# A Perceiver kernel without its block of preparation: weight parts made in pieces, the plan of chunks by two small matmuls

## The diff under test

`prepare_stage` is gone, and its work stands at the head of `cross_stage`. ScalarE makes the high part and VectorE the low part of the weights in 14 pieces (four of Wq, four of the key half of Wkv, two of its value half, four of Wout), and TensorE waits for the piece that it needs. The latents of batch 0 are normalised first, those of the other three batches and the pieces of Wout within item 0. The plan is built from two small matmuls and fewer steps on VectorE, and the loops wait for it after item 0. The small loads are issued by ScalarE, the large ones by SyncE in another order. GpSimd zeroes `t.o`. The square root and the reciprocal of the latents' normalisation become Ln and Exp. The raw weights now share their space with the low parts.

```diff
-def prepare_stage(nc, t, sems, args):
...
+    def weight_piece(n):
+
+        if n < 4:
+            (hi, lo), raw, at = t.wq, t.wq_raw, (slice(None), slice(0, KC), slice(n * 256, n * 256 + 256))
+        elif n < 8:
+            (hi, lo), raw, at = t.wkv, t.wkv_raw, (slice(None), slice(0, KC), slice(n * 256 - 1024, n * 256 - 768))
+        elif n < 10:
+            (hi, lo), raw, at = t.wkv, t.wkv_raw, (slice(None), slice(0, KC), slice(n * 512 - 3072, n * 512 - 2560))
+        else:
+            (hi, lo), raw, at = t.wout, t.wout_raw, (slice(None), slice(n * 2 - 20, n * 2 - 18), slice(0, D))
+        return hi[at], lo[at], raw[at]
+
+    key_cols, value_cols = slice(0, H * DH), slice(H * DH, 2 * H * DH)
+
...
+        if before:
+            before()
+        eng.wait_ge(s["plan_done"], 1)
...
 
-        return (t.proj, t.turn[0], t.turn[1])[u % 3] if first else (t.turn[1], t.turn[1], t.proj, t.turn[1])[u]
+        if first and u >= 2:
+            return t.s_ps[1][:, 2 * u - 4:2 * u - 2, :].rearrange("p u n -> p (u n)")
+        return t.turn[u] if first else (t.turn[1], t.turn[1], t.proj, t.turn[1])[u]
...
         def _(sp):
+            rows = args["x"].rearrange("b (t p) d -> p (b t) d", p=P)
+            wkv = args["L0_xattn_Wkv"].rearrange("(k p) n -> p k n", p=P)
+            sp.dma_start(t.mask_cols[:], args["mask_BxS2_bk0"].rearrange("b (c k) -> (b c) k", k=CH)).then_inc(s["mask_loaded"], 16)
+            sp.dma_start(t.x[:, 0:QT, :], rows[:, 0:QT, :]).then_inc(s["first_x_loaded"], 16)
+            sp.dma_start(t.wq_raw[:], args["L0_xattn_Wq"].rearrange("(k p) n -> p k n", p=P)).then_inc(s["wq_loaded"], 16)
+            sp.dma_start(t.wkv_raw[:, :, key_cols], wkv[:, :, key_cols]).then_inc(s["wk_loaded"], 16)
+            sp.dma_start(t.wkv_raw[:, :, value_cols], wkv[:, :, value_cols]).then_inc(s["wv_loaded"], 16)
+            sp.dma_start(t.x[:, QT:TILES, :], rows[:, QT:TILES, :]).then_inc(s["x_loaded"], 16)
+            sp.dma_start(t.wout_raw[:], args["L0_xattn_Wout"].rearrange("(k p) n -> p k n", p=P)).then_inc(s["wout_loaded"], 16)
+
+            sp.wait_ge(s["plan_rows"], 1)
+            sp.dma_start(t.plan_flat[0:1, :].rearrange("p (b c) -> p b c", b=B), t.plan_rows[:]).then_inc(s["plan_moved"], 16)
+            sp.wait_ge(s["plan_done"], 1)
...
                     if kind == "latents":
                         pe.wait_ge(s["q_ready"], 4 * b + 4)
+                    if isinstance(m, int):
+                        pe.wait_ge(s["w_lo"], 8)
                     project_keys(2, kts * P)
                 elif j == 1:
                     pe.wait_ge(s["k_ready"], 4 * m + 3)
+                    if isinstance(m, int):
+                        pe.wait_ge(s["w_lo"], 10)
                     project_values(0, 3 - kts)
...
+            def output_weights():
+                pe.wait_ge(s["w_lo"], 14)
+
+            pe.wait_ge(s["flags_ready"], 2)
+            pe.matmul(t.pv_ps[:, 0, 0:1], t.below[:].rearrange("p b c -> p (b c)"), t.listed[:, NCH:NCH + 1], start=True, stop=True).then_inc(s["flags_ranked"], 1)
+            pe.wait_ge(s["keys_spread"], 1)
+            pe.matmul(t.pv_ps[0:B, 1, 0:NCH + 1], t.row_of[:], t.listed[:], start=True, stop=True).then_inc(s["keys_listed"], 1)
+            pe.wait_ge(s["ident_loaded"], 16)
             turn_tokens(0)
             pe.wait_ge(s["x_ready"], 1)
             for u in range(4):
-                if u == 3:
-                    pe.wait_ge(s["q_ready"], 1)
+                pe.wait_ge(s["w_lo"], u + 1)
                 query(0, u, True)
-            pe.wait_ge(s["q_ready"], 4)
+            pe.wait_ge(s["w_lo"], 5)
             project_keys(0, KB)
+            pe.wait_ge(s["w_lo"], 6)
             pe.wait_ge(s["k_ready"], 1)
             project_keys(1, KB)
-            walk(pe, body)
+            pe.wait_ge(s["q_ready"], 4)
+            pe.wait_ge(s["plan_rows"], 1)
+            walk(pe, body, output_weights)
 
...
+                            weights_hi(range(10, 14))
                 if kind == "half" and not final:
                     query_hi(b + 1, 2, False)
                     query_hi(b + 1, 3, False)
 
+            def first_deviations(tiles, value):
+                act.wait_ge(s["latents_step"], 5 * value - 3)
+                act.activation(t.x_std[:, tiles], t.x_mv[:, tiles, 1], ACT.Ln, bias=t.eps[:]).then_inc(s["latents_step"], 1)
+                act.wait_ge(s["latents_step"], 5 * value - 2)
+                act.activation(t.x_rstd[:, tiles], t.x_std[:, tiles], ACT.Exp, scale=-0.5).then_inc(s["latents_step"], 1)
+
+            def weights_hi(pieces):
+                for n in pieces:
+                    hi, lo, raw = weight_piece(n)
+                    act.activation(hi, raw, ACT.Copy).then_inc(s["w_hi"], 1)
+
             act.preload_act_table_set("natural_log_exp_and_others")
+            key_of = args["first_key"].rearrange("b (c o) -> (b c) o", o=1)
+            act.dma_start(t.ident[:], args["ident"]).then_inc(s["ident_loaded"], 16)
+            act.dma_start(t.key_row[:], args["first_key"].rearrange("(o b) c -> o (b c)", o=1).partition_broadcast(P).rearrange("p o n -> p (o n)")
+                          ).then_inc(s["keys_loaded"], 16)
+            with nc.allow_non_contiguous_dma("a number for each partition"):
+                act.dma_start(t.key_col[:], key_of).then_inc(s["keys_loaded"], 16)
+            act.dma_start(t.iota[:], args["iota"]).then_inc(s["norm_loaded"], 16)
+            for col, name in enumerate(("g1", "b1", "g2", "b2")):
+                with nc.allow_non_contiguous_dma("a vector of the width onto the partitions"):
+                    act.dma_start(t.norm[:, col // 2, (col % 2) * KC:(col % 2 + 1) * KC], args[f"L0_xattn_{name}"].rearrange("(k p) -> p k", p=P)
+                                  ).then_inc(s["norm_loaded"], 16)
+            first_deviations(slice(0, QT), 1)
             deviations(0)
+            act.wait_ge(s["wq_loaded"], 16)
+            weights_hi(range(0, 4))
             tokens_hi(0)
-            for u in range(4):
-                query_hi(0, u, True)
+            act.wait_ge(s["wk_loaded"], 16)
+            weights_hi(range(4, 6))
+            query_hi(0, 0, True)
+            weights_hi(range(6, 8))
+            query_hi(0, 1, True)
+            query_hi(0, 2, True)
+            act.wait_ge(s["wv_loaded"], 16)
+            weights_hi(range(8, 10))
+            query_hi(0, 3, True)
...
+            pool.memset(t.o[:], 0.0).then_inc(s["state_zero"], 1)
             walk(pool, body)
...
+            def weights_lo(pieces):
+                for n in pieces:
+                    hi, lo, raw = weight_piece(n)
+                    dve.wait_ge(s["w_hi"], n + 1)
+                    dve.tensor_tensor(lo, raw, hi.bitcast(F32), ALU.subtract).then_inc(s["w_lo"], 1)
+
+            def latent_moments(tiles, value):
+                for k in tiles:
+                    last = dve.bn_stats(t.x_stats[:, k, :], t.x[:, k, :])
+                last.then_inc(s["latents_step"], 1)
+                dve.wait_ge(s["latents_step"], 5 * value - 4)
+                for k in tiles:
+                    last = dve.bn_aggr(t.x_mv[:, k, :], t.x_stats[:, k, :])
+                last.then_inc(s["latents_step"], 1)
+
+            def latents_normed(tiles, value):
+                dve.wait_ge(s["latents_step"], 5 * value - 1)
+                for k in tiles:
+                    last = dve.tensor_scalar(t.raw[:, 1 + k // QT, k % QT, :], t.x[:, k, :], t.x_mv[:, k, 0:1], t.x_rstd[:, k:k + 1],
+                                             ALU.subtract, ALU.mult)
+                last.then_inc(s["latents_step"], 1)
 
...
+                    if prev is None and j == 1:
+                        dve.wait_ge(s["x_loaded"], 16)
+                        latent_moments(range(QT, TILES), 2)
+                    elif prev is None and j == 4:
+                        latents_normed(range(QT, TILES), 2)
+                    elif prev is None and j in (5, 7):
+                        weights_lo(range(10, 12) if j == 5 else range(12, 14))
...
+            def compare_chunks():
+                dve.wait_ge(s["ident_loaded"], 16)
+                dve.tensor_reduce(t.row_of[:], t.ident[:].rearrange("p (b c) -> p b c", b=B), X_AXIS, ALU.add).then_inc(s["plan_step"], 1)
+                dve.wait_ge(s["keys_loaded"], 32)
+                dve.tensor_scalar(t.below[:].rearrange("p b c -> p (b c)"), t.key_row[:], t.key_col[:], None, ALU.is_ge).then_inc(s["plan_step"], 1)
+                dve.wait_ge(s["flags_ready"], 1)
+                dve.tensor_tensor(t.own_key[:], t.key_col[:], t.listed[:, NCH:NCH + 1], ALU.mult).then_inc(s["plan_step"], 1)
+                dve.wait_ge(s["plan_step"], 2)
+                dve.tensor_tensor(t.below[:], t.below[:], t.row_of[:].unsqueeze(2).broadcast_to([P, B, NCH]), ALU.mult
+                                  ).then_inc(s["flags_ready"], 1)
+
+            def rank_flags():
+                dve.wait_ge(s["flags_ranked"], 1)
```

(114 more changed lines are left out.)

## What the kernel has to compute

```python
# x (4, 256, 256), ctx_1024 (4, 4096, 256), mask (4, 4096)
def _L0_xattn_ref(x, latents, mask, g1, b1, g2, b2, Wq, Wkv, Wout):
    # 16 heads of 64; Wq (256, 1024), Wkv (256, 2048), Wout (1024, 256)
    xn = layer_norm(x, g1, b1)
    ln_lat = layer_norm(latents, g2, b2)
    q = ln_lat @ Wq
    kv = jnp.concatenate([xn, ln_lat], axis=1) @ Wkv
    k, v = jnp.split(kv, 2, axis=-1)
    ...
    weight = jnp.einsum('bhld,bhnd->bhln', q * scale, k * scale)
    weight = jnp.where(full_mask[:, None, None, :], weight, neg)
    weight = jax.nn.softmax(weight.astype(jnp.float32), axis=-1).astype(q.dtype)
    out = jnp.einsum('bhln,bhnd->bhld', weight, v)
    return out.transpose(0, 2, 1, 3).reshape(b, l, heads * dim_head) @ Wout

x = x + _L0_xattn_ref(ctx_1024, _layernorm(x), mask, ...)
x = x + _L0_attn_ref(_layernorm(x), L0_attn_Qw, L0_attn_Kw, L0_attn_Vw)
x = x + _L0_ffn_ref(_layernorm(x), ...)          # two layers
```

## Baseline

| | |
|---|---|
| median of 3 runs | 1147.8 us (1145.19 to 1147.82) |
| the profiled execution: its own time, its span | 1153.08 us, 1151.3 us |
| mean granted TensorE clock over the span | 0.963 of full speed |
| TensorE matmul busy (PE) | 1035.8 us, 90% |
| VectorE busy (DVE) | 841.9 us, 73% |
| ScalarE busy (ACT) | 647.5 us, 56% |
| GpSimd busy (POOL) | 219.9 us, 19% |

### Profiler output for the unedited kernel

One profiled execution on the slowest core, in us unless ns is written; L12 is line 12 of the kernel. 1 busy time (PEld: TensorE's weight loads), 2 busy tenths in 40 slices (PEclk: granted clock), 3 DMA queues, 4 the chain that ended last, 5 costly groups with the idle time before them and its releaser, 6 DMA issues. The chain is left out here.

```text
span 1151.3 us, 25457 instructions
## 1 busy us (share of the span) xinstructions
PE 1035.8 (90%) x8612; PEld 959.3 (83%) x8613; DVE 841.9 (73%) x3038; ACT 647.5 (56%) x1491; POOL 219.9 (19%) x259
## 2 busy tenths in 40 slices
PE   0499999999899999899999998667999999999977
PEld 0489999989899989899989997556788899889876
DVE  8487777777577777577776765776978879889642
ACT  3265666565455655456564554334757677767742
POOL 1011111111011110111111110850004313263222
PEclk9999999999899999899999998888989999999997
DMA  5000000000000000000000000700001000010001
GB/s 185 11 11 12 2 9 1 11 3 11 13 3 0 11 3 11 13 2 0 11 12 1 3 1 2 209 5 1 2 1 43 15 1 20 20 55 2 2 1 37
DMA packets 28753, 21.66 MB, mean 19 GB/s; under 512 B 13328, under 2 KB 26468, under 8 KB 28392
## 3 DMA queue, kind: packets, MB, share of 16 engines
q1 hardware_dynamic: 28648, 20.29, 5.9%
HBM read 19.17 MB, written 1.05 MB: 18 GB/s over the span
## 5 line engine op out<-in xcount | busy, mean ns | idle before, releaser
L332 PEld LDWEIGHTS pv_ps<-v,pt 128*128 128x128 f32 x1792 | 214.4, 192 | 8.1 <-issue 3.2
L332 PE MATMUL pv_ps<-v,pt 128*128 128x65 f32 x1792 | 214.9, 272 | 1.8 <-DVE o L675 1.7
L653 DVE CUSTOM_DVE_ANT_0 s_sb<-s_ps,pen,mstate 128x256 f32<-128x256 f32 (+1 forms) x512 | 199.9, 447 | 17.7 <-issue 13.2
L486 ACT ACTIVATE probs<-s_sb,mbias 128x256 f32<-128x256 f32 (+1 forms) x512 | 203.1, 469 | 0.0
L570 POOL TENSOR_TENSOR o<-o,alpha 128x260 f32<-128x260 f32 x128 | 84.0, 656 | 587.1 <-ACT alpha L480 587.1
L495 ACT ACTIVATE pt<-turn 128x512 f32<-128x512 f32 x128 | 76.3, 596 | 145.5 <-PE turn L319 133.0
L319 PE MATMUL turn<-ident,probs 128*128 128x128 f32 x896 | 126.9, 283 | 0.2 <-ACT pt L495 0.2
L319 PEld LDWEIGHTS turn<-ident,probs 128*128 128x128 f32 x896 | 101.2, 147 | 10.1 <-issue 1.0
L675 DVE TENSOR_TENSOR o<-o,pv_ps 128x260 f32<-128x260 f32 x128 | 54.2, 423 | 60.3 <-PE pv_ps L332 44.6
L308 PE MATMUL s_ps<-kh,qh 64*128 64x256 f32 (+1 forms) x512 | 80.4, 310 | 12.9 <-issue 8.1
L625 DVE TENSOR_TENSOR kl<-proj,kh 128x512 fp32r<-128x512 f32 (+1 forms) x64 | 42.0, 657 | 60.9 <-ACT kh L473 60.2
(11 more groups left out here) (287 smaller groups left out, 2797.9 us busy)
## 6 DMA issues: line engine op xcount, KB each, us to landing
raw<-in_ctx SPq DMA_DIRECT2D x24, 128.0 KB, 2.0
f_wqkv_raw<-in_L_ffn_wqkv SPq DMA_DIRECT2D x6, 512.0 KB, 4.1
wkv_raw<-in_L_xattn_Wkv SPq DMA_DIRECT2D x1, 2048.0 KB, 10.0
f_w_raw<-in_L_ffn_w SPq DMA_DIRECT2D x8, 256.0 KB, 5.7
f_w_raw<-in_L_ffn_w SPq DMA_DIRECT2D x2, 640.0 KB
x<-in_x SPq DMA_DIRECT2D x1, 1024.0 KB, 5.6
wq_raw<-in_L_xattn_Wq SPq DMA_DIRECT2D x1, 1024.0 KB, 11.9
wout_raw<-in_L_xattn_Wout SPq DMA_DIRECT2D x1, 1024.0 KB, 14.1
```

The source lines that it names most:

```text
L332: last = pe.matmul(t.pv_ps[:, u, :], t.pt[g % 2][:, u, kt, :], t.v[:, kt, h, :], start=(kt == 0), stop=(kt == kts - 1))
L486: last = act.activation(t.probs[g % 2][:, u, 0:kts * P], t.s_sb[g % 2][:, u, 0:kts * P], ACT.Exp, bias=t.mbias[:, at:at + 1], scale=0.125)
L653: last = dve.tensor_tensor_reduce(out=t.s_sb[g % 2][:, u, 0:width], in0=t.s_ps[g % 2][:, u, 0:width], in1=t.pen[:, 0:width], scale=1.0, sc ...
```

## Timing with the edit

New time over old: 0.9845, so faster.

The kernel after takes 1129.94 us (median of 4 runs, 1128.95 to 1131.83) against 1147.81 us before (4 runs, 1145.19 to 1151.05): 17.9 us less, ratio 0.9845 with a 95% interval of 0.9816 to 0.9874. The profiled execution took 1130.55 us with a span of 1128.8 us.

What follows compares the result with a forecast made beforehand. TensorE was taken to bound the kernel, behind a serial head set by VectorE's preparation. The head's 25 us saved less 4 lost in item 0 made 21 us off, 1127 us, with a range of 1119 to 1135.

Steps and rivals of the forecast that it cites:

- the main cause: Head: VectorE's preparation leaves TensorE's serial path, so the second low key part ends some 25 us earlier.
- the 21 forecast: Whole kernel: 25 us saved at the head less 4 us lost in item 0, 21 us off.
- The head: Before item 0: first query matmul at 17 to 18 us, second low key part ending at 31 to 33, some 25 earlier.
- Small loads, comparison and first moments: Start of the head: done by about 9 us; waits for small loads ahead of the tokens may cost up to 5 more.
- A piece of 512 numbers: VectorE's low parts of weights in the head: 0.55 us each, from 4.40 us for 4096 numbers.
- Item 0 and the entry of the loop: Item 0: deferred moments, normalisation and Wout pieces on busy VectorE and ScalarE; 4 us of 7 counted as lost.
- The strongest way to a slower kernel: TensorE's matmuls: deeper clock dips later cost 3% of 1035.8 us, 31 us, giving 1158 us; slower at 0.03.

## Looking back

### Why the prediction held, and where its terms missed

The prediction was 1127 us in a range of 1119 to 1135; measured are 1129.94. The direction and the main cause were right. The range held in part by luck: at a token load in the middle of item 1 only 12.2 us of the 21 forecast were left, which would have made 1135.6 us, and 5.7 us that no term of the prediction counted came behind it.

**Main cause.** Before the change VectorE worked through the old plan, all latents and the weights' low parts one after another, and TensorE waited for it: the first token statistics stood at 36.08 us. After it they stand at 11.82, and the second low key part, which releases the dense work, starts at 34.73 instead of 56.85 us. These 22.1 us are the source of the gain. Of the parts tested alone, leaving the other batches' latents and Wout to item 0 is worth 6.9 us of the head (with nothing deferred the key part starts at 41.63 us), though it costs more than that behind it. The plan by small matmuls is worth 4 us (with the old plan put back, the key part starts at 38.75 and the kernel takes 1136.95 us). Taking Wq's low part off GpSimd is worth 2.4 us at the key part, shown in the kernel before: VectorE's next part fell from 6.58 to 2.27 us; the total did not resolve it. Making the pieces in order of use is worth 1.4 us at the key part and 0.1 at the load in the middle of item 1. The rest of the head's saving was not split up by a run; the trace before shows VectorE zeroing `t.o` for 1.79 us there, which GpSimd now does.

**The head: 25 us expected, 22.1 measured.** The prediction put the first query matmul at 17 to 18 and the end of the second low key part at 31 to 33; they came at 19.20 and 35.4. Small loads, comparison and first moments were to be done by about 9 us; VectorE stood until 8.89 for a small load alone and ended these moments at 10.17, and it stood another 1.4 us for the norm vectors. A piece of 512 numbers took it 0.64 to 0.69 us, where 0.55 were counted. Then TensorE waited 2.49 us between the two key parts for VectorE, which made the value pieces first, and its granted clock stood at 0.50 behind that.

**Item 0 and the entry of the loop: 4 us expected, 9.9 measured; this step failed.** From the second low key part to the token load in the middle of item 1 it takes 58.9 us, before 49.0. The prediction counted the deferred work as load on VectorE and ScalarE in item 0. For item 0 itself its 4 us were the right size: to item 1's second low key part it takes 37.5 us, before 33.3. VectorE's moments and ScalarE's pieces of Wout cost these 4.2 us with the half clock behind TensorE's waits, and each hides the other: moving one away into a wait of the head left the load at 94.25 or 93.77 us (93.65 with neither moved), moving both brought item 0 to 33.4 us and the load to 88.61. The other 5.7 us were put at nothing: before the loop TensorE waits for the last low piece of Wout. It stands for 3.88 us, and the clock is at 0.50 behind it. From item 1's key part to the load it takes 21.4 us, before 15.7; with that piece made two steps earlier the wait is 0.42 us and the stretch 15.9. With nothing deferred the whole took 49.5 us, and the load came 2.6 us earlier than in the changed kernel although the head was 6.9 us longer. Deferring was no gain at that point.

**What made up for it.** The 5.7 us between 12.2 at that load and 17.9 in the medians arise in instructions that the change does not touch. In the profiles the stretch from there to the end took 1045.5 us before and 1035.2 after; this is 10.3 us and not 5.7, as the profiled execution before took 1153.08 us, 5.3 above its median. The 10.3 us come with the granted clock. In the rest of the cross-attention (4.3 us) two places make 1.5 and 1.6 us: at one of them TensorE waits 1.49 us before and 1.50 after, and the clock then goes to 0.58 before and stays at 1.00 after, as the rows show, the first of the kernel before and the second of the changed one:

```profile
596.00:600.00 4.00, 4.00 (x20) 3.72 (x18) 3.17 (x14) 1.38 (x3) 0.00 (x0) 0.58 0.02 4
```

```profile
581.00:585.00 4.00, 4.00 (x34) 3.53 (x31) 3.56 (x16) 2.25 (x6) 0.00 (x0) 1.00 0.01 4
```

In the two later stages (6.0 us) the kernel before has 20 us at a clock of 0.78 and 0.71 (843 to 863 us), where the changed one has 1.00 at the same work (826 to 846 us). Executions of one kernel differ in the same way: of the changed kernel with only VectorE's moments moved, two took 1128.44 and 1129.57 us at a mean clock of 0.967, two 1141.68 and 1142.05 at 0.957, and the kernel before ran from 1144.03 us at 0.973 to 1153.26 at 0.963. Both profiles of the kernel before, as it was and with Wq's low part on VectorE, lie on the long side from the load on (1045.5 and 1041.6 us); whether the change itself makes such falls of the clock rarer was not tried and stays open.

**The strongest way to a slower kernel,** deeper clock dips later, did not come about: the mean granted clock is 0.965 against 0.963. The new dips came early, in the head, in item 0 and behind the entry of the loop.

### What to carry to other kernels

Work at a serial head can be worth its full time (the plan's 4.0 us there were 4.1 at the load in item 1), and work moved from there into a stage where TensorE is all but full can cost more than it did at the head (6.9 us saved, 9.4 lost with the deferred latents and Wout): count the waits and the half clock behind them, on every engine that gets a share. When two additions sit side by side on different engines, take both away before calling either harmless. Let a wait ahead of a loop whose trip count comes from data be fulfilled well before: here the awaited piece ended at 74.54 us and TensorE's next matmul started at 76.95, and what fills these 2.4 us the profile does not show. Before reading a change of a few us in a total, compare the granted clocks of the same stretches.

### What was not expected of the hardware

- TensorE's granted clock stood at 0.50 (1.2 GHz) behind a wait of 2.49 us in the changed kernel and at 1.00 behind a wait of 2.51 us, with the same instructions around it, in the kernel that makes Wout's pieces earlier within item 0. Late in the cross-attention it fell to 0.58 behind a wait of 1.49 us in the kernel before, and stayed at 1.00 behind one of 1.50 us in the changed kernel.
- In both kernels the first query matmuls (256 columns) start 0.21 us apart, until 23.8 us in the changed one and 46.3 in the one before, and 0.12 us apart from there on, while the granted clock of these stretches reads 1.00.
- A low part of 2048 numbers in each partition took VectorE 6.58 us beside GpSimd's work and 2.27 us without.
- A key list of 0.5 KB took 7.2 us from issue to landing on ScalarE's queue while the weights came in on SyncE's; an identity matrix of 64 KB, issued 0.9 us earlier, took 2.0.
- The same instructions from the middle of item 1 to the end took from 1035.0 to 1046.1 us over the ten kernels' profiles.
